# Second mixture of experts: results added to the output by an accumulating scatter, in place of a combine stage

## The edit

The combine stage is removed. Routing stores h to the output, and stores for every token the weights of all 8 experts behind the token's row (rows of 520 elements instead of 512). In the expert stage each gathered row brings its weights; ScalarE keeps them, VectorE picks the block's expert and multiplies the block after the down bias. The scatter goes to the rows of the output and adds (`compute_op=ALU.add`); slots without a token get a row number past the end, which the bound drops. Each scatter waits until the one before has landed.

```diff
@@ -958,8 +958,8 @@
         self.slot = k.sb(f"{name}_slot", [P, TILES, top], I32)
         self.expert = k.sb(f"{name}_expert", [P, self.blocks], I32)
         nc = k.nc
-        self.rows = nc.dram_tensor(f"{name}_rows", (TOKENS, D), F32).ap()
         if ring:
+            self.rows = nc.dram_tensor(f"{name}_rows", (TOKENS, D), F32).ap()
             self.place = k.sb(f"{name}_place", [P, self.blocks], I32)
             self.split = k.sb(f"{name}_split", [P, self.blocks], I32)
             self.done = k.sb(f"{name}_done", [P, experts], I32)
@@ -968,7 +968,7 @@
         else:
             self.token = k.sb(f"{name}_token", [P, self.columns], I32)
             self.back = k.sb(f"{name}_back", [P, self.columns], I32)
-            self.result = nc.dram_tensor(f"{name}_result", (TOKENS * top + self.slots, D), F32).ap()
+            self.rows = nc.dram_tensor(f"{name}_rows", (TOKENS, D + experts), F32).ap()
 
 
 def carver(flat):
@@ -1177,13 +1173,8 @@
     steps.note(v.tensor_scalar(w.free[:, :], w.choice[:, :], 0.0, None, ALU.is_equal))
     steps.settle()
     steps.note(v.tensor_copy(r.token[:, :], w.tokenf[:, :]))
-    steps.note(v.tensor_tensor(w.free[:, :], w.free[:, :], w.unused[:, :], ALU.mult))
-    steps.note(v.scalar_tensor_tensor(out=w.choice[:, :], in0=w.tokenf[:, :], scalar=float(r.top),
-                                      in1=w.choice[:, :], op0=ALU.mult, op1=ALU.add))
-    steps.settle()
-    steps.note(v.tensor_tensor(w.choice[:, :], w.choice[:, :], w.free[:, :], ALU.add))
-    steps.settle()
-    v.tensor_scalar(r.back[:, :], w.choice[:, :], -1.0, None, ALU.add).then_inc(w.token_ready, 1)
+    v.scalar_tensor_tensor(out=r.back[:, :], in0=w.free[:, :], scalar=float(TOKENS), in1=w.tokenf[:, :],
+                           op0=ALU.mult, op1=ALU.add).then_inc(w.token_ready, 1)
 
 
 def routing_map_tensor(pe, r, w, ps_map):
@@ -2251,10 +2244,16 @@
             weights(range(RAW1))
             for g in range(GROUPS):
                 sp.wait_ge(a_ready, g + 1)
-                sp.dma_start(r.rows[g * GN:(g + 1) * GN, :].rearrange("(j p) n -> p j n", p=P), a[:, :, :])\
+                sp.dma_start(r.rows[g * GN:(g + 1) * GN, 0:D].rearrange("(j p) n -> p j n", p=P), a[:, :, :])\
                     .then_inc(rows_out, 16)
                 if g + 1 < GROUPS:
                     weights(range((g + 1) * each, (g + 2) * each))
+            for t in range(TILES):
+                sp.dma_start(d["out"][t, :, :], h[:, t, :]).then_inc(k.h_sent, 16)
+            sp.wait_ge(shares_made, 1)
+            sp.dma_start(r.rows[:, D:D + E1].rearrange("(t p) e -> p t e", p=P), shares[:, :, :])\
+                .then_inc(rows_out, 16)
+            sp.wait_ge(rows_out, 16 * (GROUPS + 1))
 
         @block.gpsimd
         def _(pool):
@@ -2298,6 +2297,13 @@
             steps.note(v.reciprocal(r.weight[:, :, 0:1], r.weight[:, :, 1:2]))
             steps.settle()
             steps.note(v.tensor_tensor(r.weight[:, :, 1:2], gap[:, :, :], r.weight[:, :, 0:1], ALU.mult))
+            steps.note(v.tensor_tensor(shares[:, :, :], w.chosen[:, 0, :, :],
+                                       r.weight[:, :, 0:1].to_broadcast([P, TILES, E1]), ALU.mult))
+            steps.settle()
+            steps.note(v.tensor_tensor(share[:, :, :], w.chosen[:, 1, :, :],
+                                       r.weight[:, :, 1:2].to_broadcast([P, TILES, E1]), ALU.mult))
+            steps.settle()
+            v.tensor_tensor(shares[:, :, :], shares[:, :, :], share[:, :, :], ALU.add).then_inc(shares_made, 1)
             routing_slots(v, steps, r, w, ps_r[:, 0:TILES * E1], ps_q[:, 0:TILES * E1])
             routing_map_vector(v, steps, r, w, ps_r[:, 0:3 * r.columns])
 
@@ -2353,7 +2359,9 @@
     up, down = k.m1_up, k.m1_down
     up_bias = k.a[:, :, :].rearrange("p j n -> p (j n)").rearrange("p (e n) -> p e n", e=E1)
     down_bias = k.sb(f"{n}_down_bias", [P, E1, D])
-    rows = [k.sb(f"{n}_rows{i}", [P, D]) for i in range(AHEAD_ROWS)]
+    rows = [k.sb(f"{n}_rows{i}", [P, D + E1]) for i in range(AHEAD_ROWS)]
+    shares, share = k.sb(f"{n}_shares", [P, GT, E1]), k.sb(f"{n}_share", [P, 2])
+    shares_kept, share_taken, summed = k.sem(f"{n}_shares_kept"), k.sem(f"{n}_share_taken"), k.sem(f"{n}_summed")
     two = lambda name, shape: [k.sb(f"{n}_{name}{part}", shape, F32R) for part in ("", "_rest")]
     rowsT = [two(f"rowsT{i}", [P, KC, P]) for i in range(2)]
     hid = [k.sb(f"{n}_hid{i}", [P, MID1]) for i in range(2)]
@@ -2387,13 +2397,19 @@
             def gather(b):
                 if b >= AHEAD_ROWS:
                     pool.wait_ge(turned, b - AHEAD_ROWS + 1)
+                    pool.wait_ge(shares_kept, b - AHEAD_ROWS + 1)
                 pool.indirect_dma_start(rows[b % AHEAD_ROWS][:, :], None, r.rows, bass.IndirectOffsetOnAxis(
                     ap=r.token[:, b:b + 1].bitcast(U32), axis=0)).then_inc(rows_in[b % AHEAD_ROWS], 16)
 
             def send_back(b):
                 pool.wait_ge(y_ready, b + 1)
-                pool.indirect_dma_start(r.result, bass.IndirectOffsetOnAxis(
-                    ap=r.back[:, b:b + 1].bitcast(U32), axis=0), y[b % 2][:, :], None).then_inc(y_out[b % 2], 16)
+                if b == 0:
+                    pool.wait_ge(k.h_sent, 16 * TILES)
+                else:
+                    pool.wait_ge(y_out[(b - 1) % 2], 16 * ((b + 1) // 2))
+                pool.indirect_dma_start(result, bass.IndirectOffsetOnAxis(
+                    ap=r.back[:, b:b + 1].bitcast(U32), axis=0), y[b % 2][:, :], None, bounds_check=TOKENS - 1,
+                    oob_is_err=False, compute_op=ALU.add).then_inc(y_out[b % 2], 16)
 
             for b in range(4):
                 gather(b)
@@ -2411,6 +2427,9 @@
                 if b >= 2:
                     act.wait_ge(up_mm, b - 1)
                 act.copy(rowsT[b % 2][0][:, :, :], ps_t[:, :, :]).then_inc(rows_cut, 1)
+                if b >= GT:
+                    act.wait_ge(share_taken, b - GT + 1)
+                act.copy(shares[:, b % GT, :], rows[b % AHEAD_ROWS][:, D:D + E1]).then_inc(shares_kept, 1)
 
             def silu(b):
                 act.wait_ge(biased, b + 1)
@@ -2459,6 +2478,12 @@
                     v.wait_ge(y_out[b % 2], 16 * (b // 2))
                 v.tensor_tensor(y[b % 2][:, :], ps_d[b % 2][:, :],
                                 down_bias[:, bass.ds(e, 1), :].rearrange("p a n -> p (a n)"), ALU.add)\
+                    .then_inc(summed, 1)
+                v.wait_ge(shares_kept, b + 1)
+                v.tensor_copy(share[:, b % 2:b % 2 + 1], shares[:, b % GT, bass.ds(e, 1)]).then_inc(share_taken, 1)
+                v.wait_ge(summed, b + 1)
+                v.wait_ge(share_taken, b + 1)
+                v.tensor_scalar(y[b % 2][:, :], y[b % 2][:, :], share[:, b % 2:b % 2 + 1], None, ALU.mult)\
                     .then_inc(y_ready, 1)
 
             rest_of_rows(0)
@@ -2534,67 +2559,13 @@
                 e = then
 
 
-def mixture_second_combine(k, d):
-
-    h, r = k.h, k.route1
-    y = k.sb("m1_y", [P, TILES, TOP1, D])
-    back = [k.sem(f"m1_back{t}") for t in range(TILES)]
...
-    with k.nc.Block() as block:
-        @block.sync
-        def _(sp):
-            for t in range(TILES):
-                sp.dma_start(y[:, t, :, :], r.result[t * P * TOP1:(t + 1) * P * TOP1, :]
-                             .rearrange("(p c) n -> p c n", c=TOP1)).then_inc(back[t], 16)
-            for t in range(TILES):
-                if t in by_pool:
-                    sp.wait_ge(pooled, by_pool.index(t) + 1)
-                else:
-                    sp.wait_ge(added, by_vector.index(t) + 1)
-                sp.dma_start(d["out"][t, :, :], h[:, t, :]).then_inc(out_sent, 16)
-            sp.wait_ge(out_sent, 16 * TILES)
-
...
 def program(nc, d):
     with ExitStack() as whole:
         k = Core(nc, whole)
         k.h = k.sb("h", [P, TILES, D])
         k.a = k.sb("a", [P, GT, D])
         k.raw2_in, k.zeroed = k.sem("raw2_in"), k.sem("zeroed")
+        k.h_sent = k.sem("h_sent")
         k.passed_pool, k.passed_pe = k.sem("passed_pool"), k.sem("passed_pe")
         constants(k)
         k.route1 = Routing(k, "m1", E1, TOP1, P)

@@ -2618,7 +2589,6 @@
             k.m1_up = [k.sb(f"m1_up{part}", [P, E1, KC, MID1], F32R) for part in ("", "_rest")]
             k.m1_down = [k.sb(f"m1_down{part}", [P, E1, MC1, D], F32R) for part in ("", "_rest")]
             run(mixture_second_route, mixture_second_experts)
-        run(mixture_second_combine)
 
 
 def columns(a):
```

More of the change, by code:

```diff
@@ L1029, in __init__ @@
             self.free = k.sb(f"{n}_free", [P, r.columns])
-            self.unused = k.sb(f"{n}_unused", [P, r.columns])
             self.item_ready = k.sem(f"{n}_item_ready")
@@ L1054, in routing_constants @@
                   allow_small_or_imprecise_dtypes=True).then_inc(w.made, 1)
-        pool.iota(w.unused[:, :], [[P, r.columns]], base=TOKENS * r.top + 1, channel_multiplier=1,
-                  allow_small_or_imprecise_dtypes=True).then_inc(w.made, 1)
```

(7 more changed lines are left out.)

## The computation

```python
_, top_idx = jax.lax.top_k(logits, K)                       # K = 2, E = 8
top_logits = jnp.take_along_axis(logits, top_idx, axis=1)
top_scores = jax.nn.softmax(top_logits.astype(jnp.float32), axis=1)
scores = jnp.zeros_like(logits).at[rows, top_idx].set(top_scores)
up = jnp.einsum('td,ehd->teh', xt, Wup) + bup
h = jax.nn.silu(up)
down = jnp.einsum('teh,eoh->teo', h, Wdown) + bdown
out = jnp.einsum('te,teo->to', scores, down)
...
h = h + _L1_ffn_ref(_layernorm(h, axis=-1), ...)            # the output
```

## Where the time went without the edit

| | us |
|---|---|
| median of 3 runs | 2066.4 (2063.88 to 2068.47) |
| the profiled execution's own time | 2061.55 |
| span of its profile | 2059.8 |
| first and last start of a scatter of results (L2395) | 1869.3, 2014.7 |

### Profiler output for the unedited kernel

The page is one execution under the profiler, slowest core; times in us unless marked ns, Lnnn a source line. Parts: engine busy times, 40 slices in busy tenths (PEclk is TensorE's granted clock), DMA queues, the critical chain, the costliest instruction groups (busy, mean ns, idle before and its releaser), DMA issues. The chain is left out here.

```text
span 2059.8 us, 28645 instructions
## 1 busy us (share of the span) xinstructions
PE 1781.7 (87%) x9736; PEld 1500.1 (73%) x9736; DVE 991.1 (48%) x1868; ACT 598.4 (29%) x1167; POOL 574.3 (28%) x557
## 2 busy tenths in 40 slices
PE   2999995799999969989799999999992999738990
PEld 1788884588888846767599999999981777417880
DVE  4766553544344453442233333333335886664555
ACT  2554553422222232111122222222212333413331
POOL 5411000040001200047255455544006420004542
PEclk9999997899999989999899999999995999869995
DMA  4200004800000041046544445544215420534436
GB/s 134 83 1 1 1 1 185 305 21 21 20 20 0 0 149 41 1 144 241 187 155 159 148 147 160 169 154 131 83 57 157 119 61 0 177 110 139 139 129 260
DMA packets 91510, 216.77 MB, mean 105 GB/s; under 512 B 13056, under 2 KB 15872, under 8 KB 90112
## 3 DMA queue, kind: packets, MB, share of 16 engines
q1 hardware_dynamic: 49600, 111.32, 15.8%
q0 software_dynamic: 19040, 62.41, 9.3%
q10 hardware_dynamic: 22752, 41.43, 6.5%
HBM read 134.12 MB, written 81.00 MB: 104 GB/s over the span
## 5 line engine op out<-in xcount | busy, mean ns | idle before, releaser
L1829 PE MATMUL m0e_ps_u<-m0e_up,m0e_rowsT 128*128 x632 | 212.7, 336 | 3.5 <-DVE m0e_rowsT_rest L1768 2.3
L1829 PE MATMUL m0e_ps_u<-m0e_up_rest,m0e_rowsT 128*128 x632 | 204.0, 323 | 0.0
L1829 PE MATMUL m0e_ps_u<-m0e_up,m0e_rowsT_rest 128*128 x632 | 203.5, 322 | 0.0
L1775 DVE TENSOR_TENSOR m0e_hid<-m0e_ps_u,m0e_act_up 128x352 f32<-128x352 f32 x79 | 41.5, 525 | 239.0 <-ACT m0e_act_up L1726 239.0
L1829 PEld LDWEIGHTS m0e_ps_u<-m0e_up,m0e_rowsT 128*128 128x128 f32 x632 | 119.2, 189 | 7.5 <-issue 5.0
L801 DVE TENSOR_TENSOR x<-ps_p,x 128x512 f32<-128x512 f32 x112 | 77.3, 691 | 93.6 <-PE ps_p L910 91.7
L1829 PEld LDWEIGHTS m0e_ps_u<-m0e_up,m0e_rowsT_rest 128*128 128x128 f32 x632 | 119.8, 189 | 0.0
L1829 PEld LDWEIGHTS m0e_ps_u<-m0e_up_rest,m0e_rowsT 128*128 128x128 f32 x632 | 119.3, 189 | 0.0
L897 PE MATMUL ps_f<-ff_aT,ff_part 128*128 128x512 f32 x256 | 103.2, 403 | 13.1 <-DVE ff_aT_rest L778 8.2
L141 POOL TENSOR_TENSOR norm_rstd<-norm_var_eps,minus_half 128x4 f32<-128x4 f32 x21 | 21.4, 1020 | 332.6 <-DVE norm_var_eps L121 195.1
L1726 ACT ACTIVATE m0e_act_up<-m0e_ps_u 128x352 f32<-128x352 f32 x79 | 36.7, 465 | 263.0 <-PE m0e_ps_u L1829 263.0
(11 more groups left out here) (369 smaller groups left out, 4614.3 us busy)
## 6 DMA issues: line engine op xcount, KB each, us to landing
m0e_raw<-in_m_up SPq DMA_DIRECT2D x64, 352.0 KB, 5.7
m0e_rows<-m_sorted ACTq DMA_DIRECT2D x79, 256.0 KB, 3.1
m_result<-m0e_y ACTq DMA_DIRECT2D x79, 256.0 KB, 3.1
m_sorted<-ff_zeros SPq DMA_DIRECT2D x9, 2048.0 KB, 18.6
m0e_raw<-in_m_down SPq DMA_DIRECT2D x48, 256.0 KB, 3.0
ff_raw<-in_ff SPq DMA_DIRECT2D x8, 1024.0 KB, 6.0
m_rows<-a SPq DMA_DIRECT2D x8, 1024.0 KB, 5.9
m_y<-m_result SPq DMA_DIRECT2D x16, 512.0 KB, 10.0
```

Source lines behind the costliest of these rows:

```text
L1775: v.tensor_tensor(hid[b % 2][:, 0:MID0], ps_u[b % 2][:, 1, 0:MID0], act_up[b % 2][:, :], ALU.mult)\
L1829: mm = pe.matmul(ps_u[b % 2][:, side, 0:MID0], rowsT[b % 2][x][:, c, :], up[w][:, bass.ds(i, 1), c, side * MID0:(side + 1) * MID0] .rearra ...
```

## Timing with the edit

The edit cost 1.4% of the run time.

| | before, us | after, us |
|---|---|---|
| median | 2065.95 (4 runs) | 2094.07 (4 runs, 2087.57 to 2101.72) |
| profiled execution's own time | 2061.55 | 2098.46 |
| span of its profile | 2059.8 | 2096.7 |

The ratio is 1.0137, with a 95% interval of 1.0095 to 1.0179: the kernel became slower, by 28 us or 1.4%.

The account below looks back on a forecast made before the run. VectorE's chain between down products, as long as TensorE's own work, was taken to bound each block, the scatter just hidden. Sum: 2066.4 - 41 + 1 + 19 + 2 = 2047 us, 8 times in 10 between 2033 and 2078.

Parts of the forecast that it names:

- The round trip of the adding scatter: Second mixture's expert blocks: each scatter waits for the one before; landing 3.9 to 4.3 us, just hidden under a 4.33 period.
- The way to the other side: Expert blocks: an accumulating scatter of 5.5 us sets the period, 64 us more, 2090 us; slower by over 0.2% had 0.24.
- The combine stage's worth: Kernel's end: without the combine stage it ends about 1 us after the last scatter lands, near 2019; some 41 us go.
- VectorE's longer chain: Between down products: copy, two waits and a 128x512 multiplication on VectorE add 0.5 us per block, 19 us in all.
- Storing h and the weights during routing: Routing: these stores fall into VectorE's slot sorting; with a handful of replaced VectorE operations, about 1 us more.

## Looking back

### Why the prediction was wrong

The main cause of the slowdown: an adding scatter must land before the next is issued, and its round trip, 4.8 us from issue to landing (the median) and 0.88 us more to the next start, is longer than the 3.83 us that a block took before. The period rose to 5.59 us on average, 67 us over 38 blocks, against 35 us won by dropping the combine stage. Two runs show that it takes both, the addition and the wait: with the scatter overwriting instead of adding and every wait kept, the kernel took 2037.4 us (period 4.15); with the additions kept but sent in turn to two tensors, so that none waits for the one just before, 2050.1 us (period 4.40). The kernel before took 2063.2 us beside them.

Point by point:

- **The round trip of the adding scatter (the step that failed).** The prediction put the landing at 3.9 to 4.3 us, "just hidden under a period of 4.33". It landed in 4.8 us. And the landing is not the round trip: the chain of waits has 0.88 us between a landing and the start of the next issue, a term that the sum put at nothing. Round trip with data: 4.8 + 0.9 = 5.7 us; three of the 38 turns, after scatters without tokens, took 3.5 us and bring the average to 5.59. The gap alone would have overturned the forecast: with the prediction's own landing, 4.1 us in the middle, it gives 5.0 us, well above 4.33. Over half of the gap, some 0.55 us, is in all likelihood not the price of waiting for a landing but came with the scatter's bound (last section; not tested). The landing was missed in two places: the issue on GpSimd took 1.58 us instead of 0.98, and the data took longer, the DMA engines being busy for 47.5% of 100 us for some 17 blocks (2.7 us per block, gather and scatter together) where they had been busy for 41.3% for 26 (1.6 us).
- **The way to the other side** was named rightly. The prediction said that a scatter of 5.5 us would set the period and make 2090 us, and gave a slower kernel 0.24; the kernel took 2094. That the mechanism was this one is shown, that the figures agree so well is in part luck: the 5.5 us were meant as the landing alone, which took 4.8, and the gap made up the rest.
- **The combine stage's worth.** The prediction took 41 us, with an end about 1 us after the last landing. It was 35 us: from the last landing to what comes next the expert stage takes 7.4 us in both kernels. It could have been read from the trace before, where the last scatter landed at 2017.4 and the combine stage's first load started at 2024.8. An end 1 us after the last landing is what the combine stage itself had (2058.8 to 2059.8). Why the expert stage takes 7.4 us stays open.
- **VectorE's longer chain.** The prediction charged 0.5 us per block, 19 us. In the changed kernel it costs nothing: with the multiplication left out there, the kernel took 2093.3 us at the same period of 5.59. With the scatter overwriting, the multiplication cost 0.23 us per block (2037.4 against 2029.5 us). Against the kernel before the whole growth of the overwriting kernel's period was 0.32 us (4.15 against 3.83). The mechanism was right and the size between one and a half times and twice too large; and since the larger of two limits sets the period, none of the 19 us was paid.
- **Storing h and the weights during routing** was to cost 1 us, and nothing of more than that is seen: from the last normalisation's start (1806.4 before, 1810.3 after) to the first gather of the expert stage (1848.2 and 1851.7) it is 41.8 and 41.4 us.

The Trainium skill, "DMA: Bandwidth & Descriptors", section "Rules for kernel authors", says that an accumulating transfer reads its destination and writes it later, that another write landing in between is lost, and that one waits for the earlier transfer's semaphore. This is why the wait is part of the addition to shared rows; no run here shows such a loss, only the price of the wait.

### What to carry to other kernels

An operation that must be serialised costs its whole round trip per turn: from the start of its issue to its landing, and the gap from the landing to the next start. Hold that sum, and not the landing alone, against the period of the loop; the longer of the two is the new period. Here two tensors added to in turn took the period from 5.59 to 4.40 us; their final sum was left out, and what it would cost no run shows. Before counting on the whole of a removed stage, look in the trace at the time between the last work of the stage before it and its own first instruction; that part stays.

### What the runs showed of the hardware

- The addition makes the issue of an indirect scatter of 128 rows longer: 1.58 us on GpSimd against 1.01 us for the same scatter, bound included, that overwrites.
- GpSimd takes longer to get from what releases a scatter to its start. The pairs below are the kernel before and the one that adds in turn to two tensors; in both a scatter waits only for VectorE's result:

```profile
1957.34 0.69 DVE L2460 TENSOR_TENSOR m1e_y<-m1e_ps_d,m1e_down_bias 128x512 f32<-128x512 f32 x1 [1.35 <-PE m1e_ps_d L2516]
...
1958.31 0.98 POOL L2395 DMA_INDIRECT m_result<-m1e_y,m_back  x1 [1.59 <-DVE m1e_y L2460]
```

```profile
1956.54 0.49 DVE L2484 TENSOR_SCALAR m1e_y<-m1e_y,m1e_share 128x512 f32<-128x512 f32 x1
...
1957.85 1.58 POOL L2408 DMA_INDIRECT out<-m1e_y,m_back  x1 [1.33 <-DVE m1e_y L2484]
```

From the end of VectorE's row to the start of the scatter it is 0.28 us in the kernel before, 0.82 us in the other, and 0.84 us in the kernel that overwrites with every wait kept. So some 0.55 us of the gap of 0.88 is not the price of waiting for a landing. The chain of waits has them behind a register move on the scatter's own line (1966.30 and the 0.55 us of issue after it), which the kernel before does not have. The likely cause is the bound, which came with the change; the gather's second wait, which came with it too, is a rival. No run left out either one, so the cause stays open. If the 0.55 us could be had back, they are worth 38 x 0.55 = 21 us by my estimate, a good part of the loss.
- The last four scatters carry no tokens. The DMA view of the kernel after from 2074 to 2090 us, in which their flights lie, counts almost no bytes:

```profile
DMA packets 632, 0.08 MB, mean 5 GB/s; under 512 B 593, under 2 KB 593, under 8 KB 632
```

They land in 2.7 us (overwriting: 2.1) and follow each other every 3.5 us ((2086.59 - 2075.97) / 3). So 3.5 us of the turn would stay with no data at all. With data the turn was 5.77 us on average ((2075.97 - 1874.19) / 35), the data's part 2.2 us.
- Of 35 scatters with tokens single ones took up to 6.6 us to land. In the two kernels that add and wait, all seven flights above 5.5 us (the 7th, 11th, 15th and 30th here, the 7th, 11th and 30th without the multiplication) had a packet of 16 KB of the queue that the profile calls "instruction" start 2.2 to 4.6 us into them, and no flight without such a packet took over 5.2 us. Of the longest flight, from 1909 to 1915.5 us:

```profile
q8 instruction: 1, 0.02, 0.9%
```

Six other such packets, five of them 3.9 to 4.8 us into a flight, delayed nothing, so this is a coincidence in time seen seven times and not a tested cause. The chain has no room to take such a delay in, so each goes into the time in full.
- An adding scatter lands no sooner when the wait for the one before is gone (4.8 us in both), and the last one that carries tokens, with no gather behind it, was followed after 5.57 us (2070.40 to 2075.97), hardly sooner than the rest. This one case speaks against the gathers on the same queue as what makes it slow. The other way round it is shown: with the additions the gathers land in 4.3 us, with the scatter overwriting and all else kept in 3.4.
